# Attention with a feed-forward layer: the last value product of a head pair goes behind the next scores, and two waits become one

## The chip, the cores and the metric

The kernel runs on 8 cores of one Trainium2 chip. Each core takes one of the 8 batch entries and does the same program on it; nothing passes between the cores. The metric is the device time in microseconds of the slowest core. Engines are named as the profile names them: PE (TensorE, matrix products), ACT (ScalarE, activations), DVE (VectorE, element-wise work), POOL (GpSimd, here only issuing the loads of weights) and SP (SyncE, issuing stores).

## The reference

`x` is 8 x 2048 x 1024. Each layer input is normalised over its last axis.

```python
def _L0_attn_ref(x, Wq, Wk, Wv, Wp):          # 16 heads of 64
    scale = 1.0 / math.sqrt(K)
    q = (x @ Wq).reshape(B, N, H, K)
    k = (x @ Wk).reshape(B, N, H, K)
    v = (x @ Wv).reshape(B, N, H, V)
    scores = jnp.einsum('bnhk,bmhk->bhnm', q, k) * scale
    attn = jax.nn.softmax(scores, axis=-1)
    out = jnp.einsum('bhnm,bmhv->bnhv', attn, v).reshape(B, N, D)
    return x + out @ Wp

def _L0_ffn_ref(x, weight, aux_weight1, aux_weight2, bias):
    h = x @ weight @ aux_weight1 @ aux_weight2     # three einsums
    return jnp.tanh(h + bias)

x = x + _L0_attn_ref(_layernorm(x, axis=-1), ...)
x = x + _L0_ffn_ref(_layernorm(x, axis=-1), ...)
```

## The kernel before

A core works on the transposed entry: 1024 features in 8 tiles of 128 partitions, 2048 tokens along the free axis. First come the layer norm, the projections to queries (`qb`), keys (`kb`) and values (`vt`), and a bound for the exponent (`cbias`). All that lies ahead of 352 us in the profile and is not touched.

The attention loop (L844) has 512 steps: 4 chunks of 512 query tokens, in each 8 head pairs, in each pair 16 blocks of 128 keys (`m` is the block). A step treats both heads of the pair at once:

- **Scores**: `emit_qk` (L606), two matmuls at L611 and L615, one per head, each using half of the rows of the array. They write `sc0` or `sc1`, by the parity of the block.
- **Exponential**: ACT at L849, 128x1024, from `sc` to the probability slot `p_un[sl]`, also by parity. It waits for the scores (`qk_mark`) and for the matmuls that last read that slot (`den_slot`); both are marks of one semaphore, `s_te`, which PE raises. The names show as `S<-sc`.
- **PV and denominators**: `emit_pv_den` (L859), four matmuls at L865, L870 (values, into `pvs`) and L875, L878 (ones, into `dns`), accumulated over the 16 blocks. I call the four together the PV of a block. They wait for the block's exponential. At `m == 0` they also wait for DVE, which must have copied `pvs` and `dns` of the pair before (`pv_evac_mark`, `recip_mark`).

Engines work their instructions in the order in which they are written. The scores are written two steps ahead (`emit_lookahead`, L853): in step t stand the scores of step t+2, and they wait for the exponential of step t, whose slot they overwrite. In an ordinary step the scores of t+2 are written first and the PV of t second. At the last block of a pair (`m == NM - 1`, L883) it is the other way round.

At a pair's end DVE copies `pvs` (L893) and `dns` (L895) to SBUF. The reciprocal of the denominators is made on ACT, as Ln and then Exp (L900, L902); `_norm` writes them after the exponential of block 1 of the next pair. DVE multiplies (L908).

From the end of a chunk on, side work for that chunk is mixed into the steps of the next: the output projection `wp` (L633), layer-norm sums (L662), three projections (L759, L777), tanh (L790, which makes ACT load another table, as Ln then does again) and the final sum and stores. `budget` (L924) spreads these pieces evenly over the steps of a chunk; they are written at the end of a step. The first chunk has no such work; in the later ones, the first half has the norm and the first projections, the second half the others and tanh. The last chunk's own tail follows the loop, from 1204 us. Weights are loaded by POOL in quarters into two slots, each load waiting for the mark of the last matmul that read its slot.

Of the kernel before, what the change touches and what calls it, by code (L numbers as in the profile page):

```python
# [18 lines left out]
NM = N // 128  # L19
# [32 lines left out]
def build_program(upto=99, dbg=False):  # L52
# [19 lines left out]
    with ctx:  # L72
# [4 lines left out]
        vt = E(nc.sbuf_tensor("vt", [128, NT * D], BF16))  # L77
# [4 lines left out]
        ones64 = E(nc.sbuf_tensor("ones64", [128, 64], BF16))  # L82
# [17 lines left out]
        s_te = ESem(E(nc.semaphore("s_te")))  # L100
        s_gp = ESem(E(nc.semaphore("s_gp")))
        gp_mark = [0]
        s_ve = ESem(E(nc.semaphore("s_ve")))
# [82 lines left out]
        def preload_flush_kb(gate_mark):  # L186
            GP.wait_ge(s_te.h, gate_mark)
            for k in range(6):
                _fl_load(k)
# [374 lines left out]
        with nc.psum_tensor("sc0", [128, 1024], F32) as sc0, \  # L564
# [6 lines left out]
            exp_slot = [0, 0]  # L571
# [34 lines left out]
            def emit_qk(t):  # L606
                c, p, m = iters[t]
                sl = m % 2
                if exp_slot[sl]:
                    TE.wait_ge(s_se.h, exp_slot[sl])  # L610
                TE.matmul(scs[sl][:, 0:512],  # L611
                          kb[0:64, 2048 * p + 128 * m: 2048 * p + 128 * (m + 1)],
                          qb[0:64, 2048 * p + 512 * c: 2048 * p + 512 * (c + 1)],
                          start=True, stop=True, tile_position=(0, 0))
                ins = TE.matmul(scs[sl][:, 512:1024],  # L615
                                kb[64:128, 2048 * p + 128 * m: 2048 * p + 128 * (m + 1)],
                                qb[64:128, 2048 * p + 512 * c: 2048 * p + 512 * (c + 1)],
                                start=True, stop=True, tile_position=(64, 0))
                qk_mark[t] = s_te.inc(ins)
# [223 lines left out]
            emit_qk(1)  # L843
            for t, (c, p, m) in enumerate(iters):  # L844
                sl = m % 2
                SE.wait_ge(s_te.h, qk_mark.pop(t))
                if den_slot[sl]:
                    SE.wait_ge(s_te.h, den_slot[sl])
                ins = SE.activation(p_un[sl], scs[sl][:], AF.Exp,  # L849
                                    bias=cbias[:], scale=0.125)  # L850
                exp_slot[sl] = s_se.inc(ins)

                def emit_lookahead(t=t):  # L853
                    if t + 2 < len(iters):
                        emit_qk(t + 2)
                        if t + 2 == len(iters) - 2 * NM - 1:
                            preload_flush_kb(qk_mark[t + 2])

                def emit_pv_den(t=t, m=m, p=p, sl=sl):  # L859
                    TE.wait_ge(s_se.h, exp_slot[sl])  # L860
                    if m == 0 and pv_evac_mark:
                        TE.wait_ge(s_ve.h, pv_evac_mark)
                    if m == 0 and recip_mark:
                        TE.wait_ge(s_ve.h, recip_mark)
                    TE.matmul(pvs[0:64, :],  # L865
                              vt[:, 1024 * m + 128 * p: 1024 * m + 128 * p + 64],
                              p_un[sl][:, 0:512],
                              start=(m == 0), stop=(m == NM - 1), tile_position=(0, 0),
                              skip_group_check=True)
                    TE.matmul(pvs[64:128, :],  # L870
                              vt[:, 1024 * m + 128 * p + 64: 1024 * m + 128 * (p + 1)],
                              p_un[sl][:, 512:1024],
                              start=(m == 0), stop=(m == NM - 1), tile_position=(0, 64),
                              skip_group_check=True)
                    TE.matmul(dns[0:64, :], ones64[:], p_un[sl][:, 0:512],  # L875
                              start=(m == 0), stop=(m == NM - 1), tile_position=(0, 0),
                              skip_group_check=True)
                    ins = TE.matmul(dns[64:128, :], ones64[:], p_un[sl][:, 512:1024],  # L878
                                    start=(m == 0), stop=(m == NM - 1),
                                    tile_position=(0, 64), skip_group_check=True)  # L880
                    den_slot[sl] = s_te.inc(ins)

                if m == NM - 1:  # L883
                    emit_pv_den()
                    emit_lookahead()
                else:
                    emit_lookahead()
                    emit_pv_den()
                if m == NM - 1:
                    VE.wait_ge(s_te.h, den_slot[sl])  # L890
                    if ao_mult_mark:
                        VE.wait_ge(s_ve.h, ao_mult_mark)
                    pv_evac_mark = s_ve.inc(VE.tensor_copy(ao_un, pvs[:]))  # L893
                    VE.wait_ge(s_ve.h, pv_evac_mark)
                    dn_cp = s_ve.inc(VE.tensor_copy(dr, dns[:]))  # L895
                    recip_mark = dn_cp

                    def _norm(cp=c, pp=p, dncp=dn_cp):
                        SE.wait_ge(s_ve.h, dncp)
                        m1 = s_se.inc(SE.activation(dr, dr, AF.Ln, bias=0.0, scale=1.0))  # L900
                        SE.wait_ge(s_se.h, m1)
                        m1 = s_se.inc(SE.activation(dr, dr, AF.Exp, bias=0.0, scale=-1.0))  # L902
                        VE.wait_ge(s_se.h, m1)
                        while wp_q:
                            wp_q.pop(0)()
                        if cp > 0:
                            VE.wait_ge(s_te.h, st["wp_mm"])
                        mm = s_ve.inc(VE.tensor_mul(ao[:, 512 * pp:512 * (pp + 1)],  # L908
                                                    ao_un, dr))
                        if pp == NCH - 1:  # L910
                            ao_ready[cp] = mm
                            wp_q.extend(lambda j=j2: emit_wp_j(cp, j) for j2 in range(NCH))
                            work_q_done[0] = 0
                            work_q.extend(tail_thunks(cp, flush=(cp == NCC - 1)))
                            work_q_len[0] = len(work_q)
                        return mm

                    pending_norm.append(_norm)
                if pending_norm and m == 1:
                    ao_mult_mark = pending_norm.pop(0)()  # L920
                if wp_q and m in (2, 4, 6, 8, 10, 12, 14, 0):
                    wp_q.pop(0)()
                it_in_c = NM * p + m
                budget = (it_in_c + 1) * work_q_len[0] // (NM * NCH)  # L924
                while work_q and work_q_done[0] < budget:
                    work_q.pop(0)()
                    work_q_done[0] += 1
# [72 lines left out]
```

## Time and profile before

| | us |
|---|---|
| median of the timed runs | 1304.8 (1301.8 to 1307.79, 2 runs) |
| the profiled execution | 1304.84 |
| span of its slowest core, the one profiled | 1303.3 |
| spans of the 8 cores | 1295.8 to 1303.3 |
| PE busy | 990.4 (76%) |
| ACT busy | 724.3 (56%) |
| DVE busy | 415.7 (32%) |
| exponentials (L849), 512 | 550.3 |

Busy times are sums over stages with different limits. A timeline row gives the start, the duration and the engine, then in brackets how long the engine was idle before and which instruction ended the wait; rows of equal kind that follow each other closely are merged (x2). Two matmuls that run in different parts of the array have nearly the same start.

### The profile page before, as it was taken

To read this page: it belongs to the slowest core of one execution; us is meant where nothing else is said; L and a number is where in the kernel's file an instruction comes from. 1 tells how busy PE (TensorE), PEld (TensorE's weight loads), DVE (VectorE), ACT (ScalarE), POOL (GpSimd) and SP (SyncE) were. 2 spreads that over 40 slices of the span, in tenths; PEclk is the share of its full clock that TensorE was granted. 3 is DMA by queue.
4 is the path that set the end of the run, shared out by engine and by line. 5 is a ranking of instruction groups with operands and counts; after the bars stand their busy time and mean duration, and the time that the engine had idled before them with its cause. 6 is when DMAs were issued, how large, how long until landed. Compare 5 with 4: busy or idle time off the path is not lost.

```text
span 1303.3 us, 15517 instructions; the slowest of 8 cores (1295.8 to 1303.3 us)
## 1 busy us (share of the span) xinstructions
PE 990.4 (76%) x5185; PEld 334.4 (26%) x5185; DVE 415.7 (32%) x558; ACT 724.3 (56%) x702; POOL 66.8 (5%) x80
## 2 busy tenths in 40 slices
PE   2245977988677777787987778798878879977676
PEld 1111423444122222222222222232222223322222
DVE  3695024044601101234222123522222352222454
ACT  0122244200599997397677629866772986677202
POOL 2000000000000000100110010010001001111100
PEclk9765999999599999999998889999887999988878
DMA  9900000021000000501543350055334004592902
GB/s 234 184 2 0 1 1 1 1 33 20 13 1 1 1 1 1 65 1 16 66 58 57 65 65 2 1 66 68 62 65 65 1 1 52 72 159 53 151 1 65
DMA packets 98938, 57.67 MB, mean 44 GB/s; under 512 B 3624, under 2 KB 97840, under 8 KB 97840
## 3 DMA queue, kind: packets, MB, share of 16 engines
q0 software_dynamic: 79040, 39.85, 24.9%
q1 hardware_dynamic: 19824, 16.83, 4.4%
q8 instruction: 47, 0.77, 0.2%
q14 instruction: 27, 0.22, 0.1%
HBM read 88.12 MB, written 8.39 MB: 74 GB/s over the span
## 4 chain that ended last, share of the span: by engine, by line
PE 46%; ACT 17%; DVE 9%; issue 6%; DMA 2%; ACTq 0%; DVEq 0%; POOLq 0%
ACT S L849 14%; PE pvs L865 9%; PE sc L611 9%; PE dns L875 5%; PE lnps L759 4%; PE wps L759 4%; PE wps L633 2%; PE pva L453 2%; PE pvb L453 2%; PE lnps L777 2%; PE wps L777 2%; DMA wbuf<-wp 2%; PE lnps L633 2%; DVE tiny L527 1%; DVE S L893 1%
## 5 line engine op out<-in xcount | busy, mean ns | idle before, releaser
L849 ACT ACTIVATE S<-sc,cbias 128x1024 bf16<-128x1024 f32 x512 | 550.3, 1111 | 188.5 <-PE dns L878 170.3
L611 PE MATMUL sc<-qb,kb 64*128 64x512 bf16 x512 | 197.4, 387 | 118.6 <-ACT S L849 109.7
L865 PE MATMUL pvs<-S,vt 128*64 128x512 bf16 x512 | 209.4, 409 | 21.6 <-DVE S L895 17.1
L870 PE MATMUL pvs<-S,vt 128*64 128x512 bf16 x512 | 210.6, 411 | 0.0
L615 PE MATMUL sc<-qb,kb 64*128 64x512 bf16 x512 | 201.4, 395 | 0.0
L878 PE MATMUL dns<-S,ones 128*64 128x512 bf16 x512 | 198.8, 388 | 0.0
L875 PE MATMUL dns<-S,ones 128*64 128x512 bf16 x512 | 198.7, 388 | 0.0
L611 PEld LDWEIGHTS sc<-qb,kb 64*128 64x128 bf16 x512 | 47.2, 93 | 334.2 <-issue 334.2
L865 PEld LDWEIGHTS pvs<-S,vt 128*64 128x64 bf16 x512 | 54.7, 107 | 147.2 <-issue 146.6
L893 DVE COPY S<-pvs 128x512 f32<-128x512 f32 x32 | 22.1, 692 | 173.6 <-PE dns L878 173.6
L408 PE MATMUL pk<-S,vt 128*128 128x512 bf16 x256 | 56.9, 379 | 2.4 <-PEq L340 2.4
L507 ACT ACTIVATE S<-kb 128x2048 bf16<-128x2048 bf16 x8 | 15.1, 1906 | 77.6 <-PE tp L477 73.9
L139 POOL DMA_DIRECT2D wbuf<-w x36 | 31.4, 874 | 503.2 <-PE sc L615 409.2
L875 PEld LDWEIGHTS dns<-S,ones 128*64 128x64 bf16 x512 | 56.5, 110 | 0.6
L878 PEld LDWEIGHTS dns<-S,ones 128*64 128x64 bf16 x512 | 56.7, 111 | 0.0
L870 PEld LDWEIGHTS pvs<-S,vt 128*64 128x64 bf16 x512 | 54.7, 107 | 0.0
L279 PE MATMUL pq0a<-S,vt 128*128 128x512 bf16 x32 | 14.9, 620 | 45.7 <-ACT S L271 45.7
L633 PE MATMUL wps<-S,wbuf 128*128 128x512 bf16 x104 | 33.7, 483 | 19.5 <-DMA wbuf<-wp 14.1
L615 PEld LDWEIGHTS sc<-qb,kb 64*128 64x128 bf16 x512 | 47.2, 93 | 0.0
L790 ACT ACTIVATE S<-S,bias_pp_sb 128x512 bf16<-128x512 bf16 x32 | 23.1, 722 | 42.0 <-DVE S L785 41.9
L329 PE MATMUL pj<-S,vt 128*128 128x512 bf16 x192 | 43.3, 390 | 3.9 <-ACT qb L296 3.9
L417 ACT CAST kb<-pk 128x1024 bf16<-128x1024 f32 x16 | 16.2, 1012 | 49.1 <-PE pk L408 49.1
(159 smaller groups left out, 1157.3 us busy)
## 6 DMA issues: line engine op xcount, KB each, us to landing
wbuf<-w POOLq DMA_DIRECT2D x36, 512.0 KB, 6.1
xr<-x SPq DMA_DIRECT2D x4, 2048.0 KB, 23.9
out<-xr SPq DMA_DIRECT2D x128, 64.0 KB, 1.7
wbuf<-wp POOLq DMA_DIRECT2D x14, 512.0 KB, 6.5
vt<-w POOLq DMA_DIRECT2D x8, 512.0 KB, 21.6
vt<-wq POOLq DMA_DIRECT2D x4, 512.0 KB, 31.5
vt<-wk POOLq DMA_DIRECT2D x4, 512.0 KB, 48.1
wbuf<-wv POOLq DMA_DIRECT2D x4, 512.0 KB, 30.4
```

The costliest lines, as they stand in the source:

```text
L408: ins = TE.matmul(pj[sl][:, 512 * n2:512 * (n2 + 1)], wsl[:, i, 128 * jj:128 * (jj + 1)], S_ap[:, 2048 * i + 1024 * hf + 512 * n2: 2048 * ...
L453: ins = TE.matmul(pvh[h][:, 512 * n2:512 * (n2 + 1)], wsl[:, i, 128 * jj:128 * (jj + 1)], S_ap[:, 2048 * i + 1024 * h + 512 * n2: 2048 * i ...
L611: TE.matmul(scs[sl][:, 0:512], kb[0:64, 2048 * p + 128 * m: 2048 * p + 128 * (m + 1)], qb[0:64, 2048 * p + 512 * c: 2048 * p + 512 * (c + 1)],
L615: ins = TE.matmul(scs[sl][:, 512:1024], kb[64:128, 2048 * p + 128 * m: 2048 * p + 128 * (m + 1)], qb[64:128, 2048 * p + 512 * c: 2048 * p ...
L633: ins = TE.matmul(acc[:], wsl[:, i, 128 * jj:128 * (jj + 1)], ao[:, 512 * i:512 * (i + 1)], start=(i == 0), stop=(i == NCH - 1))
L759: ins = TE.matmul(acc[:], wsl[:, i, 128 * jj:128 * (jj + 1)], rhs_of(i), start=(i == 0), stop=(i == NCH - 1))
L777: ins = TE.matmul(acc[:], wsl[:, i, 128 * jj:128 * (jj + 1)], h2st[:, 512 * i:512 * (i + 1)], start=(i == 0), stop=(i == NCH - 1))
L849: ins = SE.activation(p_un[sl], scs[sl][:], AF.Exp, bias=cbias[:], scale=0.125)
L865: TE.matmul(pvs[0:64, :], vt[:, 1024 * m + 128 * p: 1024 * m + 128 * p + 64], p_un[sl][:, 0:512], start=(m == 0), stop=(m == NM - 1), tile ...
L870: TE.matmul(pvs[64:128, :], vt[:, 1024 * m + 128 * p + 64: 1024 * m + 128 * (p + 1)], p_un[sl][:, 512:1024], start=(m == 0), stop=(m == NM ...
L875: TE.matmul(dns[0:64, :], ones64[:], p_un[sl][:, 0:512], start=(m == 0), stop=(m == NM - 1), tile_position=(0, 0), skip_group_check=True)
L878: ins = TE.matmul(dns[64:128, :], ones64[:], p_un[sl][:, 512:1024], start=(m == 0), stop=(m == NM - 1), tile_position=(0, 64), skip_group_ ...
```

## The change

In every step, the last block of a pair included, the scores of step t+2 are now written ahead of the PV of step t; the two inner functions are gone and their bodies stand in the loop. And where ACT had two waits ahead of an exponential, it has one, for the larger of the two marks.

```diff
-                SE.wait_ge(s_te.h, qk_mark.pop(t))
+                qm = qk_mark.pop(t)
                 if den_slot[sl]:
-                    SE.wait_ge(s_te.h, den_slot[sl])
+                    SE.wait_ge(s_te.h, max(qm, den_slot[sl]))
+                else:
+                    SE.wait_ge(s_te.h, qm)
                 ins = SE.activation(p_un[sl], scs[sl][:], AF.Exp,
                                     bias=cbias[:], scale=0.125)
                 exp_slot[sl] = s_se.inc(ins)
-
-                def emit_lookahead(t=t):
-                    if t + 2 < len(iters):
-                        emit_qk(t + 2)
...
-                def emit_pv_den(t=t, m=m, p=p, sl=sl):
-                    TE.wait_ge(s_se.h, exp_slot[sl])
...
-                if m == NM - 1:
-                    emit_pv_den()
-                    emit_lookahead()
-                else:
-                    emit_lookahead()
-                    emit_pv_den()
+                if t + 2 < len(iters):
+                    emit_qk(t + 2)
+                    if t + 2 == len(iters) - 2 * NM - 1:
+                        preload_flush_kb(qk_mark[t + 2])
+                TE.wait_ge(s_se.h, exp_slot[sl])
...
```

PE's order at the end of the first pair, before: `sc1` is the scores of block 1 of the next pair, `sc0` behind it those of block 2, and the first PV that waits for s_ve (DVE's semaphore) too is that of block 0.

```order
L865 MATMUL pvs<-S,vt 64x512 [waits s_se]
L870 MATMUL pvs<-S,vt 64x512
L875 MATMUL dns<-S,ones64 64x512
L878 MATMUL dns<-S,ones64 64x512
L611 MATMUL sc1<-qb,kb 128x512 [waits s_se]
L615 MATMUL sc1<-qb,kb 128x512
L611 MATMUL sc0<-qb,kb 128x512 [waits s_se]
L615 MATMUL sc0<-qb,kb 128x512
L865 MATMUL pvs<-S,vt 64x512 [waits s_se,s_ve]
```

The same place in the changed kernel:

```order
L611 MATMUL sc1<-qb,kb 128x512 [waits s_se]
L615 MATMUL sc1<-qb,kb 128x512
L863 MATMUL pvs<-S,vt 64x512 [waits s_se]
L868 MATMUL pvs<-S,vt 64x512
L873 MATMUL dns<-S,ones64 64x512
L876 MATMUL dns<-S,ones64 64x512
L611 MATMUL sc0<-qb,kb 128x512 [waits s_se]
L615 MATMUL sc0<-qb,kb 128x512
L863 MATMUL pvs<-S,vt 64x512 [waits s_se,s_ve]
```

The PV of block 15 has moved behind the scores of block 1 of the next pair. Between it and the PV that waits for DVE there is now one scores pair, before there were two.

PE's order where the third pair of a second half ends, in the second chunk, before; here the side work of the step (a piece of a projection, L777) follows:

```order
L865 MATMUL pvs<-S,vt 64x512 [waits s_se]
L870 MATMUL pvs<-S,vt 64x512
L875 MATMUL dns<-S,ones64 64x512
L878 MATMUL dns<-S,ones64 64x512
L611 MATMUL sc1<-qb,kb 128x512 [waits s_se]
L615 MATMUL sc1<-qb,kb 128x512
L777 MATMUL wps<-S,wbuf 128x512 [waits d_w0,s_ve]
L777 MATMUL wps<-S,wbuf 128x512 x7
L611 MATMUL sc0<-qb,kb 128x512 [waits s_se]
L615 MATMUL sc0<-qb,kb 128x512
```

And in the changed kernel:

```order
L611 MATMUL sc1<-qb,kb 128x512 [waits s_se]
L615 MATMUL sc1<-qb,kb 128x512
L863 MATMUL pvs<-S,vt 64x512 [waits s_se]
L868 MATMUL pvs<-S,vt 64x512
L873 MATMUL dns<-S,ones64 64x512
L876 MATMUL dns<-S,ones64 64x512
L777 MATMUL wps<-S,wbuf 128x512 [waits d_w0,s_ve]
L777 MATMUL wps<-S,wbuf 128x512 x7
L611 MATMUL sc0<-qb,kb 128x512 [waits s_se]
L615 MATMUL sc0<-qb,kb 128x512
```

The same two groups have changed places; the side work stays behind both. This happens at 31 places, one for every pair but the last. The orders of DVE, ACT, POOL and SP are the same in both kernels, but for the line numbers.

## Rows read from the trace of the kernel before

**Rows 1.** Windows, slowest core: length, busy time by engine, PEclk, DMA share, GB/s

```profile
352.00:357.00 5.00, 4.07 (x18) 0.87 (x18) 0.00 (x0) 3.73 (x4) 0.00 (x0) 0.50 0.00 0
352.00:514.00 162.00, 124.80 (x782) 34.62 (x780) 16.33 (x24) 148.21 (x147) 0.00 (x0) 0.98 0.00 1
709.00:714.00 5.00, 3.37 (x22) 1.05 (x22) 2.08 (x3) 4.73 (x6) 0.00 (x0) 1.00 0.23 59
714.00:719.00 5.00, 2.91 (x14) 0.65 (x16) 0.69 (x1) 4.14 (x5) 0.00 (x0) 0.71 0.18 52
```

**Rows 2.** Timeline over the end of the first head pair

```profile
369.49 2.12 ACT L849 ACTIVATE S<-sc,cbias 128x1024 bf16<-128x1024 f32 x2 [0.19 <-PE dns L878]
...
370.75 0.37 PE L611 MATMUL sc<-qb,kb 64*128 64x512 bf16 x1 [0.36 <-ACT S L849]
...
371.07 0.40 PE L865 MATMUL pvs<-S,vt 128*64 128x512 bf16 x1
...
371.32 0.38 PE L878 MATMUL dns<-S,ones 128*64 128x512 bf16 x1
...
371.76 0.38 PE L865 MATMUL pvs<-S,vt 128*64 128x512 bf16 x1
...
371.80 2.17 ACT L849 ACTIVATE S<-sc,cbias 128x1024 bf16<-128x1024 f32 x2 [0.19 <-PE dns L878]
...
372.31 0.39 PE L615 MATMUL sc<-qb,kb 64*128 64x512 bf16 x1
372.49 0.69 DVE L893 COPY S<-pvs 128x512 f32<-128x512 f32 x1 [21.36 <-PE dns L878]
...
373.28 0.69 DVE L895 COPY S<-dns 128x512 f32<-128x512 f32 x1
374.06 0.63 ACT L900 ACTIVATE S<-S 128x512 f32<-128x512 f32 x1
...
374.12 0.38 PE L865 MATMUL pvs<-S,vt 128*64 128x512 bf16 x1 [0.67 <-ACT S L849]
...
375.32 2.10 ACT L849 ACTIVATE S<-sc,cbias 128x1024 bf16<-128x1024 f32 x2
```

**Rows 3.** Timeline at the start of the first chunk, PE

```profile
354.78 0.60 PE L615 MATMUL sc<-qb,kb 64*128 64x512 bf16 x1
355.31 0.63 PE L865 MATMUL pvs<-S,vt 128*64 128x512 bf16 x1
...
356.31 0.60 PE L611 MATMUL sc<-qb,kb 64*128 64x512 bf16 x1
```

**Rows 4.** Who waited for L895: whole; 352 to 516; 516 to 640; 750 to 875

```profile
  PE pvs L865: 17.1, 19
...
  PE pvs L865: 5.2, 7
...
  PE pvs L865: 3.8, 4
...
  PE pvs L865: 4.1, 4
```

**Rows 5.** Timeline, end of the third pair of a second half

```profile
709.01 0.69 DVE L895 COPY S<-dns 128x512 f32<-128x512 f32 x1
709.78 1.28 ACT L900 ACT_TABLE_LOAD   x1
...
713.58 0.37 PE L611 MATMUL sc<-qb,kb 64*128 64x512 bf16 x1 [1.63 <-ACT S L849]
```

**Rows 6.** Timeline, ends of a second and of a first pair of second halves

```profile
677.46 0.69 DVE L895 COPY S<-dns 128x512 f32<-128x512 f32 x1
...
680.10 1.28 ACT L900 ACT_TABLE_LOAD   x1
...
884.46 1.90 PE L759 MATMUL lnps<-qb,wbuf 128*128 128x512 bf16 x8
886.29 0.39 PE L611 MATMUL sc<-qb,kb 64*128 64x512 bf16 x1
```

**Rows 7.** Who waited for whom: engine, line, waited for, us in total, times, longest

```profile
ACT S L849 <- PE dns L878: 170.3, 179, 25.1
```

More of the change, by code:

```diff
@@ L851, in build_program @@
                 exp_slot[sl] = s_se.inc(ins)
-                def emit_lookahead(t=t):
-                    if t + 2 < len(iters):
-                        emit_qk(t + 2)
-                        if t + 2 == len(iters) - 2 * NM - 1:
-                            preload_flush_kb(qk_mark[t + 2])
-                def emit_pv_den(t=t, m=m, p=p, sl=sl):
-                    TE.wait_ge(s_se.h, exp_slot[sl])
[L861 to L881, printed above, removed]
@@ L883, in build_program @@
-                if m == NM - 1:
-                    emit_pv_den()
-                    emit_lookahead()
-                else:
-                    emit_lookahead()
-                    emit_pv_den()
+                if t + 2 < len(iters):
[3 more added lines that the diff above has]
+                TE.wait_ge(s_se.h, exp_slot[sl])
+                if m == 0 and pv_evac_mark:
+                    TE.wait_ge(s_ve.h, pv_evac_mark)
@@ new lines, in build_program @@
+                if m == 0 and recip_mark:
+                    TE.wait_ge(s_ve.h, recip_mark)
+                TE.matmul(pvs[0:64, :],
+                          vt[:, 1024 * m + 128 * p: 1024 * m + 128 * p + 64],
+                          p_un[sl][:, 0:512],
+                          start=(m == 0), stop=(m == NM - 1), tile_position=(0, 0),
+                          skip_group_check=True)
+                TE.matmul(pvs[64:128, :],
+                          vt[:, 1024 * m + 128 * p + 64: 1024 * m + 128 * (p + 1)],
+                          p_un[sl][:, 512:1024],
+                          start=(m == 0), stop=(m == NM - 1), tile_position=(0, 64),
+                          skip_group_check=True)
@@ L889, in build_program @@
+                TE.matmul(dns[0:64, :], ones64[:], p_un[sl][:, 0:512],
+                          start=(m == 0), stop=(m == NM - 1), tile_position=(0, 0),
+                          skip_group_check=True)
+                ins = TE.matmul(dns[64:128, :], ones64[:], p_un[sl][:, 512:1024],
+                                start=(m == 0), stop=(m == NM - 1), tile_position=(0, 64),
+                                skip_group_check=True)
+                den_slot[sl] = s_te.inc(ins)
                 if m == NM - 1:
```

## The prediction

> **What bounds the kernel now.** The window table comes first [rows 1]. The first attention chunk (352 to 514 us) keeps ACT busy for 148.21 of 162.00 us, at a granted TensorE clock of 0.98: there the exponentials set the pace. Later stages carry the feed-forward work on PE as well. So the same delay can cost something in one stage and nothing in another, and the places have to be read one by one.
>
> I then read the timeline over the end of the first head pair [rows 2]. A head pair has 16 key blocks; I call its last two 14 and 15, and n0, n1, n2 the first of the next pair. What to see, in order: exp 15 is the second of the two at 369.49 and ends at 369.49 + 2.12 = 371.61; it lets PV 15 start at 371.76. After PV 15, PE starts the scores of n1 (372.31). DVE waits for PV 15, starts its first copy at 372.49, and ends its second at 373.28 + 0.69 = 373.97. Two engines stand behind that second copy: ACT's Ln at L900 starts at 374.06, PE's PV n0 at 374.12. Exp n2, at 375.32, has no idle time on its row: it follows Ln and the second Exp directly. So the chain over a pair's end is exp 15, PV 15, copy, copy, Ln, Exp, exp n2.
>
> **The change, part by part.** The scores of n1 are put ahead of PV 15 at every pair's end but the last, 31 of 32 places. The matmuls are the same in number, so PE gets no more to do; the order on DVE, ACT and POOL stays.
>
> What it removes: nothing that I can find on the path. Exp n1 is the only consumer of the moved scores. It needs them, and also PV 15, because blocks of one parity share a probability slot. Whichever of the two PE does last sets it free, at nearly the same time. In block 14 the scores start at 370.75 and the denominators end at 371.32 + 0.38 = 371.70, 0.95 us; at the pair's end PV 15 starts at 371.76 and the scores of n1 end at 372.31 + 0.39 = 372.70, 0.94 us [rows 2]. Exp n1 wins and loses nothing.
>
> What it adds: PV 15 starts later by what a scores pair holds PE. In block 14 that is 371.07 - 370.75 = 0.32 us [rows 2]. The same step at the start of the chunk, where the granted clock is 0.50 (the level of 1.2 GHz) [rows 1], takes 355.31 - 354.78 = 0.53 us [rows 3]. I take 0.32, since the pair ends lie nearly all at the upper level, and keep 0.53 for the upper bound. DVE's copies, Ln, PV n0 and exp n2 then all come 0.32 us later, where nothing else is late.
>
> Where it counts. The list of who waited for the second copy names PE's PV 19 times, 17.1 us in all: 7 in the first chunk, 4 in the first half of the second, and 4 in each of the other two chunks, whose lists read the same [rows 4]. The first pair's end is not among the 7, but its PV n0 starts 0.15 us behind the copy all the same [rows 2]; that makes 20. PE's wait there is 17.1 / 19 = 0.90 us on average, and ACT starts Ln 0.09 us after the copy. Both engines move, so no slack further on takes the delay back, and transfers issued on PE's marks move along: 20 x 0.32 = 6.4 us.
>
> The other 11 changed places lie in the second halves of the three later chunks. At the third place of such a half (3 of them) ACT loads a table at 709.78, right behind the copy that ends at 709.70, then does Ln, and PE later waits 1.63 us for exp n2 [rows 5]: 3 x 0.32 = 1.0 us. At the first place (3) eight projection matmuls of 1.90 us start at 884.46, and the scores behind them (886.29) have no idle time [rows 6]: PE is covered for longer than exp n2 would be late. Cost 0; bare, it would be 1.0 us. At the other 5 ACT is late by itself: at the second place its table load at 680.10 comes with no wait for DVE, two microseconds after the copy [rows 6]. Cost 0; bare, 5 x 0.32 = 1.6 us.
>
> ACT's two waits ahead of each exponential become one, on the larger mark of the same semaphore. Except at n1 the smaller mark is that of the scores, passed long before PV lets ACT go. The trace doesn't show the wait itself, so I bound it. Exp n0 starts 0.10 us after the denominators' end (371.80 against 371.70) with two waits, Ln 0.09 us after its copy with one [rows 2]: 0.01 us at the 179 exponentials that waited for PE [rows 7], 1.8 us. At the other end, half of the 0.10 us is the second wait: 0.05 x 179 = 9.0 us. I take 0, close to the first, since a passed wait can be dealt with while the other is still open. As a cost the bounds are -9.0 and 0.
>
> The Trainium skill (Perfetto Trace Analysis, "Sequencer-only Instruction") says that the reported time of such an instruction leaves out its wait, and that the sequencer fetches the next one only afterwards. By that rule the first wait's decoding lies ahead of the second one and not behind it; the sum would stay as it is. No row here shows a wait instruction.
>
> Sum: 6.4 + 1.0 + 0 + 0 = 7.4 us. The profiled execution took 1304.84 us (span 1303.3), which is also the median of the timed runs, 1304.8. Forecast: 1304.8 + 7.4 = 1312.2 us, 0.6% slower. A measurement of this kernel tells about 2% from no change (26 us), so this counts as the same.
>
> **The rivals.**
>
> Absorbed: after the first chunk PE's feed-forward work sets the pace and makes the 0.32 us up again, so that only the first chunk pays: 8 x 0.32 = 2.6 us, 1307.4 us. For it: the covered places of rows 6. Against it: at 12 later places PE itself waits for the copy [rows 4].
>
> Faster, by the waits: if a second wait costs half of the 0.10 us, 9.0 us are won and 7.4 lost, 1303.2 us. Exponentials are freed by PE 179 times, and it decides for faster once a wait is worth more than 7.4 / 179 = 0.041 us. With the absorbed case beside it, 1304.8 + 2.6 - 9.0 = 1298.4 us. Against it: 0.10 with two waits, 0.09 with one [rows 2].
>
> Slower, by the clock: PE's wait ahead of PV n0 grows from 0.90 to 1.22 us. Behind the wait of 1.63 us the granted clock fell: 709 to 714 at 1.00 with PE busy 3.37 of 5 us, 714 to 719 at 0.71 [rows 1, 5], which is 2.9 us at the lower level (0.29 x 5 / 0.5). There a block takes 356.31 - 354.78 = 1.53 us [rows 3] against half of 371.80 - 369.49, 1.15 us [rows 2]: a quarter of the stretch is lost. At all 31 places: 31 x 2.9 x 0.25 = 22.5 us, with the 7.4 above 1334.7 us, slower by 2.3%. It decides from the point at which the longer waits themselves pull the clock down. Against it: the first chunk holds 0.98 over its eight gaps of some 0.7 us [rows 1, 4].
>
> The Trainium skill (TensorE: Matmul & The Clock Gate, Part 1) ties the clock to how busy PE has lately been, and so speaks against a change that lengthens PE's waits. The fall behind 714 in rows 1 agrees with it; by that rule alone the time would be that of this rival.
>
> That the change does nothing is not likely: PE's order differs at 31 places.
>
> **How the numbers follow.** Forecast 0.65; absorbed 0.15; faster by the waits 0.12, nearly all of it within 2%; clock 0.03; anything else 0.05. The bounds: below, 1298.4 us; above, all 31 places at 0.53 us give 16.4, 1321.2 us. Of these I leave out a tenth on each side, which with timed runs 6 us apart gives 1302 to 1318 us. Faster by over 2% needs waits far dearer than any row: 0.01. Slower by over 2% is the clock case: 0.03. The same: 0.96.
>
> **What would show it.** Against the end of exp 15, PV 15 should start 0.47 us late instead of 0.15, with the scores of n1 in its old place. PE's wait for the second copy should go from 17.1 us to some 23.5, and a pair of the first chunk take 0.32 us longer. Exp n1 and the blocks inside a pair (2.31 us for two) stay. If PV 15 comes late but the copies do not, my chain is wrong; if the pairs grow in the first chunk and not in the first halves of the others, the delay is absorbed; if two blocks inside a pair take less than 2.31 us, the waits were worth something; if the granted clock of the first chunk falls below 0.98, the clock case holds.

## The result, and the profile after

The changed kernel took 1313.15 us (median), the kernel before 1305.05 us on the same chips. The ratio is 1.0059, with a 95% interval of 1.0045 to 1.0073: 5.9 to 9.5 us slower, 7.7 us by the ratio. Three of the 13 timed runs of the changed kernel, at 1348 to 1407 us, had the cores of one die at a lower granted clock, as some of the kernel before have too; the ratio leaves such runs out. The forecast was 1312.2 us, 7.4 us slower.

The timeline of the changed kernel over the end of the first head pair, slowest core, answers to [rows 2]; the core has reached its loop 2.3 us later:

```profile
373.81 0.37 PE L611 MATMUL sc<-qb,kb 64*128 64x512 bf16 x1
...
374.13 0.40 PE L863 MATMUL pvs<-S,vt 128*64 128x512 bf16 x1
...
374.37 0.38 PE L876 MATMUL dns<-S,ones 128*64 128x512 bf16 x1
374.86 0.69 DVE L884 COPY S<-pvs 128x512 f32<-128x512 f32 x1 [21.50 <-PE dns L876]
...
375.66 0.69 DVE L886 COPY S<-dns 128x512 f32<-128x512 f32 x1
376.44 0.63 ACT L891 ACTIVATE S<-S 128x512 f32<-128x512 f32 x1 [0.47 <-DVE S L886]
376.49 0.38 PE L863 MATMUL pvs<-S,vt 128*64 128x512 bf16 x1 [1.03 <-DVE S L886]
```

The scores of n1 stand first, PV 15 follows after 374.13 - 373.81 = 0.32 us, and behind PV 15 everything has its old distance: 0.11 us to the first copy, 0.80 to the second, 0.09 to Ln, 0.15 to PV n0. What changed is the idle time in the brackets: ACT now waits 0.47 us ahead of Ln, PE 1.03 instead of 0.67.

The list of who waited for the second copy (L886 now, L895 in [rows 4]) shows the same over the whole run:

```profile
  PE pvs L863: 25.3, 22
  ACT S L891: 12.8, 23
  ACT L891: 2.7, 4
```

PE waits 25.3 us at 22 places, where it was 17.1 at 19; the prediction had put it at some 23.5. Exp n1 was to win and lose nothing; it comes 1.01 us behind exp n0 in the first chunk where it was 1.06 (the part on the waits comes back to this).

Counting from one pair's first exponential to the next pair's, the steady pairs of the first chunk went from 19.72 to 20.04 us in the median of the 8 cores. The pairs in the first halves of the later chunks with no fall of the clock in them went from 28.62 to 28.94 us (the fourth), from 19.91 to 20.23 (the first), each 0.32.

But a part of the first chunk lost more. The windows of the changed kernel, the same columns as [rows 1]:

```profile
475.00:480.00 5.00, 2.74 (x16) 0.85 (x18) 2.08 (x3) 4.36 (x6) 0.00 (x0) 0.89 0.00 0
480.00:485.00 5.00, 4.49 (x26) 0.95 (x22) 0.00 (x0) 3.55 (x5) 0.00 (x0) 0.77 0.00 0
```

and ACT's timeline over it:

```profile
476.65 0.63 ACT L891 ACTIVATE S<-S 128x512 f32<-128x512 f32 x1 [0.54 <-DVE S L886]
...
480.85 1.11 ACT L851 ACTIVATE S<-sc,cbias 128x1024 bf16<-128x1024 f32 x1 [0.84 <-PE dns L876]
482.39 2.12 ACT L851 ACTIVATE S<-sc,cbias 128x1024 bf16<-128x1024 f32 x2 [0.42 <-PE dns L876]
484.70 2.12 ACT L851 ACTIVATE S<-sc,cbias 128x1024 bf16<-128x1024 f32 x2 [0.19 <-PE dns L876]
...
497.88 0.63 ACT L891 ACTIVATE S<-S 128x512 f32<-128x512 f32 x1 [0.54 <-DVE S L886]
```

The granted clock fell to its lower level (1.2 GHz) behind the pair's end, ACT waited 0.84 and 0.42 us for PE instead of 0.19, and the step from Ln to Ln is 497.88 - 476.65 = 21.23 us. The fall is there, at the same point of the chunk, on seven of the eight cores; the eighth has three falls elsewhere in the chunk. Before, two of the eight cores had one at all. The prediction had named a granted clock below 0.98 in the first chunk as the sign of its clock case. The same window as in [rows 1], on the profiled core of the changed kernel:

```profile
352.00:514.00 162.00, 122.83 (x760) 33.80 (x760) 15.58 (x25) 143.13 (x142) 0.00 (x0) 0.97 0.00 1
```

It has 0.97, so by the letter the sign is there; what it is worth is worked out below.

### The profile page after: what moved, and what is told of

It reads as the page before. It is cut to its first block, busy times and chain, and to the rows that moved or that the text cites. A ratio compares the mean times of both kernels' runs of the same rounds, so it can differ in the third digit from the quotient of the medians.

```text
span 1311.5 us, 15007 instructions; the slowest of 8 cores (1298.6 to 1311.5 us)
## 1 busy us (share of the span) xinstructions
PE 998.2 (76%) x5185; PEld 333.9 (25%) x5185; DVE 415.7 (32%) x558; ACT 724.2 (55%) x702; POOL 66.8 (5%) x80
## 4 chain that ended last, share of the span: by engine, by line
PE 43%; ACT 19%; DVE 9%; issue 6%; DMA 2%; DVEq 0%; ACTq 0%; POOLq 0%
ACT S L851 16%; PE sc L611 8%; PE pvs L863 8%; PE dns L873 5%; PE lnps L759 4%; PE wps L759 4%; PE pva L453 2%; PE pvb L453 2%; PE wps L633 2%; PE lnps L777 2%; PE lnps L633 2%; DMA wbuf<-wp 2%; PE wps L777 1%; DVE tiny L527 1%; DVE S L886 1%
## 5 line engine op out<-in xcount | busy, mean ns | idle before, releaser
L611 PE MATMUL sc<-qb,kb 64*128 64x512 bf16 x512 | 200.7, 392 | 117.0 <-ACT S L851 107.7
L863 PE MATMUL pvs<-S,vt 128*64 128x512 bf16 x512 | 213.2, 416 | 25.3 <-DVE S L886 25.3
L868 PE MATMUL pvs<-S,vt 128*64 128x512 bf16 x512 | 213.9, 418 | 0.0
L615 PE MATMUL sc<-qb,kb 64*128 64x512 bf16 x512 | 204.8, 400 | 0.0
L876 PE MATMUL dns<-S,ones 128*64 128x512 bf16 x512 | 202.7, 396 | 0.0
L873 PE MATMUL dns<-S,ones 128*64 128x512 bf16 x512 | 202.6, 396 | 0.0
```

The costliest lines, as they stand in the source:

```text
L611: TE.matmul(scs[sl][:, 0:512], kb[0:64, 2048 * p + 128 * m: 2048 * p + 128 * (m + 1)], qb[0:64, 2048 * p + 512 * c: 2048 * p + 512 * (c + 1)],
L615: ins = TE.matmul(scs[sl][:, 512:1024], kb[64:128, 2048 * p + 128 * m: 2048 * p + 128 * (m + 1)], qb[64:128, 2048 * p + 512 * c: 2048 * p ...
L863: TE.matmul(pvs[0:64, :], vt[:, 1024 * m + 128 * p: 1024 * m + 128 * p + 64], p_un[sl][:, 0:512], start=(m == 0), stop=(m == NM - 1), tile ...
L868: TE.matmul(pvs[64:128, :], vt[:, 1024 * m + 128 * p + 64: 1024 * m + 128 * (p + 1)], p_un[sl][:, 512:1024], start=(m == 0), stop=(m == NM ...
L873: TE.matmul(dns[0:64, :], ones64[:], p_un[sl][:, 0:512], start=(m == 0), stop=(m == NM - 1), tile_position=(0, 0), skip_group_check=True)
```

## The experiments

In the table, "open pairs" are the 19 whose time should grow (the first chunk without its first pair, and the first halves of the later chunks without the pair that begins the chunk): their summed time and, of it, the time at the lower clock level, both means over the cores of the profiled execution. "First-chunk pair" is a pair with no fall of the clock.

| kernel | ratio to before (95%) | first-chunk pair, us | open pairs, us | at the lower level, us |
|---|---|---|---|---|
| before | | 19.72 | 422.7 | 4.7 |
| the changed kernel | 1.0059 (1.0045 to 1.0073) | 20.04 | 431.7 | 14.5 |
| one wait only | 0.9993 (0.9981 to 1.0005) | 19.71 | 422.9 | 5.5 |
| new order only | 1.0081 (1.0048 to 1.0114) | 20.04 | 431.7 | 14.5 |
| scores twice, ahead | 1.0075 (1.0060 to 1.0090) | 20.26 | 433.6 | 7.7 |
| scores twice, behind | 0.9993 (0.9977 to 1.0009) | 19.71 | 422.9 | 5.1 |
| denominators first, old order | 0.9945 (0.9924 to 0.9966) | 19.44 | 418.8 | 5.5 |
| denominators first, new order | 1.0031 (1.0015 to 1.0046) | 19.68 | 429.6 | 19.6 |
| last wait last | 0.9928 (0.9903 to 0.9953) | 19.45 | 416.6 | 0.0 |
| both, old order | 0.9909 (0.9892 to 0.9927) | 19.39 | 415.8 | 0.0 |
| all reciprocals on DVE | 1.0110 (1.0094 to 1.0126) | 19.25 | 456.1 | 42.7 |
| both, and some reciprocals on DVE | 0.9733 (0.9705 to 0.9761) | 18.98 | 412.9 | 0.0 |
| the same in the new order | 0.9787 (0.9759 to 0.9814) | 19.31 | 417.8 | 4.3 |

**The two parts of the change, each alone.** One kernel is that of before with this edit, the other is the changed kernel with it undone:

```diff
-                SE.wait_ge(s_te.h, qk_mark.pop(t))
+                qm = qk_mark.pop(t)
                 if den_slot[sl]:
-                    SE.wait_ge(s_te.h, den_slot[sl])
+                    SE.wait_ge(s_te.h, max(qm, den_slot[sl]))
+                else:
+                    SE.wait_ge(s_te.h, qm)
```

> The kernel before with only the two waits of ACT merged into one; the order of PE is that of before. Theory (the order is the price, the waits are free): ratio to before 1.000, two blocks inside a pair 2.31 us, a pair of the first chunk 19.73 us. Rival (the merged wait wins a little, and the moved PV loses more than 0.32 us a place): 1 to 9 us faster than before, ratio 0.993 to 0.999.

> The changed kernel with two waits of ACT again; PE has the new order. Theory: as the changed kernel, ratio to before 1.006 (plus 7 to 8 us), a pair of the first chunk 20.04 us. Rival (the merged wait wins a little): slower than the changed kernel by 1 to 9 us, ratio 1.007 to 1.013.

Measured: 0.9993 with one wait alone, 1.0081 with the order alone. The first interval holds 1, the second holds the whole change's 1.0059. A first-chunk pair is 19.71 us in the one and 20.04 in the other. The order is the price; the merged wait is not seen in the time. Its rival, a second wait worth 0.05 us at 179 exponentials (0.7% of the run), lies outside the interval. The second run alone would not decide: 1.0081 lies in its rival's range of 1.007 to 1.013, and its interval holds the theory's 1.006 too; the first one does.

**The same extra work of PE, ahead of PV 15 and behind it.** The scores of n1 are made twice at every changed place, once in each order:

```diff
 # the changed kernel
                 if t + 2 < len(iters):
                     emit_qk(t + 2)
+                    if m == NM - 1:
+                        emit_qk(t + 2)
 # the kernel before
                 if m == NM - 1:
                     emit_pv_den()
                     emit_lookahead()
+                    if t + 2 < len(iters):
+                        emit_qk(t + 2)
```

> The changed kernel, with the scores of n1 made twice ahead of PV 15 (the same product again into the same place: 62 more matmuls). Theory (what stands between exp 15 and PV 15 is paid at the 20 open places): a first-chunk pair 20.36 us, again 0.32 more, 6.4 us slower than the changed kernel and 14 us slower than before, ratio 1.011; where the granted clock falls more often with PE's longer idle time, a little more or less. Rival (only the changed order as such costs, or only the falls of the clock do): a first-chunk pair stays 20.04 us, ratio 1.006.

> The kernel before, with the scores of n1 made twice behind PV 15: the same 62 more matmuls as in the kernel above, but off the chain. Theory: hidden in PE's wait for the copies, a first-chunk pair 19.72 us as before; only places where PE has no idle time (some 6 to 11) pay 0.32 us each: 2 to 3.5 us slower than before, ratio 1.0015 to 1.003. Rival (PE's work counts wherever it stands): a first-chunk pair 20.04 us, ratio 1.006 or more.

Ahead of PV 15 the second pair of scores is paid for, though with 0.22 us and not the 0.32 expected (20.26 against 20.04), and the ratio is 1.0075, not 1.011. The timeline of that kernel shows why:

```profile
395.81 0.37 PE L611 MATMUL sc<-qb,kb 64*128 64x512 bf16 x1
...
396.03 0.37 PE L611 MATMUL sc<-qb,kb 64*128 64x512 bf16 x1
...
396.35 0.40 PE L865 MATMUL pvs<-S,vt 128*64 128x512 bf16 x1
...
397.15 0.69 DVE L886 COPY S<-pvs 128x512 f32<-128x512 f32 x1 [16.53 <-PE dns L878]
```

From scores to scores are 396.03 - 395.81 = 0.22 us, from scores to PV 0.32. The tenth between them goes with the step from one kind of matmul to the other; what it consists of was not tried. Behind PV 15 the same 62 matmuls cost nothing that can be measured, where 2 to 3.5 us were expected:

```profile
394.23 0.39 PE L611 MATMUL sc<-qb,kb 64*128 64x512 bf16 x1
394.45 0.38 PE L611 MATMUL sc<-qb,kb 64*128 64x512 bf16 x1
...
394.97 0.37 PE L611 MATMUL sc<-qb,kb 64*128 64x512 bf16 x1
...
396.05 0.63 ACT L902 ACTIVATE S<-S 128x512 f32<-128x512 f32 x1
396.10 0.38 PE L865 MATMUL pvs<-S,vt 128*64 128x512 bf16 x1 [0.74 <-ACT S L849]
```

The second scores at 394.45 end before exp n0 frees the scores of n2 (394.97), and PE still waits 0.74 us. It is nearly the limit, though: exp n1 has to wait for the second scores and comes 1.28 us behind exp n0 instead of 1.06, which uses up the 0.16 us that ACT was idle ahead of Ln. So it isn't how much PE does that counts at a pair's end, but what stands ahead of PV 15. The pair whose end PE covers with a projection (the sixth of a chunk) grew from 30.17 to 30.39 us, the 0.22 again, where before and after the change it is 30.17 and 30.18: there the amount counts and the order doesn't.

The kernel with the scores ahead shows one thing more. It has the longer chain and the longer wait of PE ahead of PV n0, 1.28 us in a first-chunk pair against 1.07, and yet only 7.7 us of its open pairs lie at the lower level, against 14.5 in the changed kernel. None of that is in the first chunk, on any core. Its open pairs should be 19 x 0.22 = 4.2 us longer and are 1.9 us longer.

**The denominators copied first.** In either order of PE:

```diff
-                    pv_evac_mark = s_ve.inc(VE.tensor_copy(ao_un, pvs[:]))
-                    VE.wait_ge(s_ve.h, pv_evac_mark)
                     dn_cp = s_ve.inc(VE.tensor_copy(dr, dns[:]))
                     recip_mark = dn_cp
+                    VE.wait_ge(s_ve.h, dn_cp)
+                    pv_evac_mark = s_ve.inc(VE.tensor_copy(ao_un, pvs[:]))
...
+                        VE.wait_ge(s_ve.h, pvcp)
                         mm = s_ve.inc(VE.tensor_mul(ao[:, 512 * pp:512 * (pp + 1)],
                                                     ao_un, dr))
```

> The changed kernel, with DVE copying the denominators ahead of the values, so that the Ln of ACT waits for one copy only. Theory (the price is paid on ACT: PV 15, copies, Ln, Exp, exp n2): the denominators' copy now ends some 0.4 us before exp n1, so Ln follows exp n1 directly, and the 0.32 us are no longer seen there; exp n2 is held by the PV of n0 by 0.1 us at most. Expected: 1.5 to 2 us slower than the next kernel (the same copies with the old order), about 1302 us. Rival (the price is the wait of PE ahead of PV n0): still 6.4 us slower than the next kernel, about 1308 us or more.

> The kernel before, with DVE copying the denominators ahead of the values. Theory (ACT's chain sets the pair's end): Ln starts directly behind exp n1, 0.25 us sooner (0.16 us of idle time and 0.09 us of overlap) at 20 places: 5 us faster than before, ratio 0.996, a first-chunk pair 19.48 us. Rival (PE's wait for both copies sets it): ratio 1.000, a first-chunk pair 19.73 us.

The old order won as expected: a pair of 19.44 us, 0.28 less than before, ratio 0.9945. The new order missed both theories. Its first-chunk pair is 0.24 us longer than the old order's, where mine said 0.1 at most and the rival 0.32, and in all it is 13 us slower by the medians, 11 by the ratios. Timeline of the new order with the denominators first, on one of its cores:

```profile
416.21 0.69 DVE L884 COPY S<-dns 128x512 f32<-128x512 f32 x1 [16.54 <-PE dns L876]
...
417.01 0.69 DVE L887 COPY S<-pvs 128x512 f32<-128x512 f32 x1
417.15 0.62 ACT L891 ACTIVATE S<-S 128x512 f32<-128x512 f32 x1
...
417.95 0.38 PE L863 MATMUL pvs<-S,vt 128*64 128x512 bf16 x1 [1.17 <-ACT S L891]
```

Ln is free of the copies, as the theory had it: the denominators' copy ends at 416.90, Ln starts at 417.15 behind exp n1. But PV n0 starts 417.95 - 417.70 = 0.25 us behind the second copy, not 0.15 [rows 2]. Swapping the copies has swapped which of PE's two waits on DVE is met last: now the first, and the second, long passed, is gone through behind it. I had left that tenth out. Exp n2 now hangs on PV n0: it comes 3.54 us behind exp n0 in the new order and 3.32 in the old one, which is 0.22 of the 0.24 us by which the pairs differ. The open pairs are 10.8 us longer than in the old order. About 5.3 of that is what their pairs with no fall of the clock differ by (0.24 to 0.33 us each); the rest goes with 19.6 us at the lower level instead of 5.5, the most of the runs with Ln and Exp on ACT.

**The last wait last.** That a passed wait costs 0.10 us if it stands behind the last one says that the kernel before has such waits too. Its own rows bear it out: DVE's first copy starts 0.11 us behind the first pair's denominators, where it has only one wait, and 0.18 behind all others, where one more follows. This edit of the kernel before, without and with the denominators first:

```diff
-                SE.wait_ge(s_te.h, qk_mark.pop(t))
-                if den_slot[sl]:
-                    SE.wait_ge(s_te.h, den_slot[sl])
+                SE.wait_ge(s_te.h, max(qk_mark.pop(t), den_slot[sl]))
...
-                        TE.wait_ge(s_ve.h, pv_evac_mark)
-                    if m == 0 and recip_mark:
-                        TE.wait_ge(s_ve.h, recip_mark)
+                        TE.wait_ge(s_ve.h, max(pv_evac_mark, recip_mark))
...
-                    VE.wait_ge(s_te.h, den_slot[sl])
                     if ao_mult_mark:
                         VE.wait_ge(s_ve.h, ao_mult_mark)
+                    VE.wait_ge(s_te.h, den_slot[sl])
                     pv_evac_mark = s_ve.inc(VE.tensor_copy(ao_un, pvs[:]))
-                    VE.wait_ge(s_ve.h, pv_evac_mark)
                     dn_cp = s_ve.inc(VE.tensor_copy(dr, dns[:]))
```

> The kernel before with the waits put in order alone (values copied first as before): DVE's wait for its old product ahead of that for PV 15, no wait between the copies, one wait of PE and of ACT. Theory (a passed wait behind the last one, and a wait between two copies, lie on the chain): DVE's first copy starts 0.10 us instead of 0.18 us behind the denominators' end, the second 0.61 us behind the first instead of 0.79; Ln starts up to 0.25 us sooner, till exp n1 binds; a first-chunk pair 19.45 to 19.5 us, the fourth pairs of the first halves 28.39 us; in all about as fast as with the denominators first, ratio 0.991 to 0.995. Rival (only the order of the two copies did it): a first-chunk pair 19.7 us, ratio 0.999.

> The kernel before with the denominators copied first, and with no passed wait behind the one that comes last: one wait of PE on DVE ahead of PV n0 instead of two, DVE's wait for its old product ahead of that for PV 15, no wait between the two copies, one wait of ACT. Theory (a passed wait that stands behind the last one costs 0.06 to 0.10 us): DVE's first copy starts 0.11 us behind the denominators' end instead of 0.18, PV n0 0.15 us behind the second copy instead of 0.25; a first-chunk pair 19.44 us, since ACT sets it; at the fourth places of the first halves 28.45 us instead of 28.72; in all 1 to 3 us faster than with the denominators first alone. Rival (passed waits are free anywhere): same as with the denominators first alone, 28.72 us there.

Both held, the second with a little more than expected: 0.9928 and 0.9909, first-chunk pairs of 19.45 and 19.39 us, and 28.39 us for the fourth pair of a first half (28.72 with the denominators first alone). Timeline with the values first:

```profile
392.19 0.38 PE L874 MATMUL dns<-S,ones 128*64 128x512 bf16 x1
...
392.68 0.69 DVE L889 COPY S<-pvs 128x512 f32<-128x512 f32 x1 [15.92 <-PE dns L874]
...
393.28 0.68 DVE L890 COPY S<-dns 128x512 f32<-128x512 f32 x1
394.06 0.63 ACT L895 ACTIVATE S<-S 128x512 f32<-128x512 f32 x1
394.11 0.38 PE L861 MATMUL pvs<-S,vt 128*64 128x512 bf16 x1 [0.47 <-ACT S L847]
```

The first copy is back at 392.68 - 392.57 = 0.11 us, and the second starts 0.60 us behind it instead of 0.79. The Trainium skill (VectorE: DVE Perf Modes, "The DRAIN you can't avoid") reports the same total for a row of copies with and without a semaphore between them, says "the semaphore costs nothing extra here", and adds that a next instruction that is not held starts earlier. For these two copies this last part is what counts: without the wait they are 0.19 us closer. The two gains on DVE, 0.19 and 0.07 us, make up 0.26 of the 0.27 us by which the first-chunk pair is shorter. PV n0 starts 0.15 us behind the second copy as before, so the merged wait of PE brings nothing where the copies stand in this order; with the denominators first it takes the 0.25 back to 0.15. PE's wait ahead of PV n0 is 0.47 us in the first chunk now, and no core has a fall of the clock in any open pair.

With both edits exp n1, Ln, Exp and exp n2 stand back to back at every pair's end of the first chunk, on all eight cores: the trace has no idle time of ACT ahead of Ln or of exp n2. There ACT's own work is all that is left of the chain.

**The reciprocal on DVE.** The next thing on the chain is Ln and Exp:

```diff
-                        SE.wait_ge(s_ve.h, dncp)
-                        m1 = s_se.inc(SE.activation(dr, dr, AF.Ln, bias=0.0, scale=1.0))
-                        SE.wait_ge(s_se.h, m1)
-                        m1 = s_se.inc(SE.activation(dr, dr, AF.Exp, bias=0.0, scale=-1.0))
-                        VE.wait_ge(s_se.h, m1)
+                        VE.wait_ge(s_ve.h, dncp)
+                        m1 = s_ve.inc(VE.reciprocal(dr, dr))
+                        VE.wait_ge(s_ve.h, m1)
```

> The kernel before, with the reciprocal of the denominators made on DVE by one instruction, and Ln and Exp of ACT gone. Theory (ACT's part of the chain binds at a pair's end): exp n2 no longer stands behind Ln and Exp but behind the PV of n0, whose end is 0.48 us ahead of it: a first-chunk pair 19.24 us, and with some less at the other places 8 to 12 us faster than before, ratio 0.991 to 0.994. Rival (ACT's Ln and Exp hide behind PE's wait): ratio 1.000. What may spoil it: DVE's own time for a reciprocal of 128x512, not in any trace so far, if it holds up the side work of the later chunks.

The first-chunk pair came out at 19.25 us, as the theory had it (19.24). The whole did not: 1.1% slower. Two groups of instructions of this kernel (busy us, mean ns of one, then idle time ahead of them):

```profile
L900 DVE RECIPROCAL S<-S 128x512 f32<-128x512 f32 x32 | 107.1, 3347 | 1.1
...
L722 ACT ACT_TABLE_LOAD x3 | 3.8, 1283 | 3.0 <-DVE vtmp L702 3.0
```

And its windows over a first half and the second half behind it, the columns of [rows 1]:

```profile
553.00:635.00 82.00, 62.24 (x345) 17.41 (x346) 41.56 (x55) 55.15 (x53) 1.75 (x2) 0.92 0.10 12
635.00:743.00 108.00, 94.77 (x540) 29.88 (x538) 39.31 (x45) 73.70 (x74) 8.76 (x10) 0.98 0.47 67
```

One reciprocal takes DVE 3.35 us. In the first halves (the first of the two windows) DVE makes what the matmuls of the layer-norm sums read, and a reciprocal ahead of it in DVE's queue holds PE up. A reciprocal, and the longest such wait in this window behind it, 2.87 us:

```profile
575.32 3.35 DVE L900 RECIPROCAL S<-S 128x512 f32<-128x512 f32 x1
...
580.55 0.38 PE L662 MATMUL lnps<-vtmp,ones 128*128 128x512 bf16 x1 [2.87 <-DVE vtmp L657]
```

PE's busy time falls to 62.24 of 82 us, from 68.18 in the kernel before, and the open pairs take 33 us more, with 42.7 us of them at the lower level. In the second halves (the second window) it is the other way round: 247.2 us in all three against 267.8, because without Ln ACT need not load its table anew behind every tanh. Tanh and Ln took 19 such loads of 1.28 us before, now tanh and the norm's Ln take 7. With the loads the fall of the clock behind them goes too: the second window has a granted clock of 0.98, and 0.94 in the kernel before. How much each of the two brings was not separated. So the reciprocal belongs on DVE in part only; this is the kernel with both edits above, with:

```diff
+                        if (cp == 0 and pp < NCH - 1) or pp in (4, 5, 6):
+                            VE.wait_ge(s_ve.h, dncp)
+                            m1 = s_ve.inc(VE.reciprocal(dr, dr))
+                            VE.wait_ge(s_ve.h, m1)
+                        else:
...
```

> The kernel with the denominators copied first and the last wait last, and with the reciprocal on DVE (one instruction, 3.35 us each in the run where DVE made all of them) only where DVE has room: inside the first chunk and in the last three norms of each later chunk's steps; elsewhere Ln and Exp of ACT as before. Theory (the run with all reciprocals on DVE lost 33 us in the first halves to DVE and won 20 us in the second halves and 0.47 us a pair in the first chunk): a first-chunk pair 18.96 us, the second halves together about 248 us instead of 266, first halves of the later chunks unchanged; 1271 to 1275 us, ratio 0.974 to 0.977. Rival (the second halves' gain hangs on the reciprocals of the first halves too, as it is the same engine's table that changes): second halves stay above 260 us, ratio 0.988.

> The kernel above in the new order of PE (scores of n1 ahead of PV 15). Theory: now the PV of n0 alone stands between the copies and exp n2, so the moved PV is paid in full: a first-chunk pair 19.28 us instead of 18.96, 0.32 us at 19 or 20 places, 6 to 9 us slower than the kernel above. Rival (the order costs only through ACT's Ln, which is gone in the first chunk): 18.96 us in the first chunk.

Measured: 1271.22 us, ratio 0.9733 (0.9705 to 0.9761), 2.7% faster than the kernel before; second halves 245.7 us, first halves as without reciprocals on DVE. It is the fastest version of this study. Its timeline in the first chunk:

```profile
394.45 0.68 DVE L891 COPY S<-pvs 128x512 f32<-128x512 f32 x1
395.05 3.34 DVE L896 RECIPROCAL S<-S 128x512 f32<-128x512 f32 x1
395.27 0.38 PE L861 MATMUL pvs<-S,vt 128*64 128x512 bf16 x1 [0.48 <-ACT S L847]
...
396.00 1.11 ACT L847 ACTIVATE S<-sc,cbias 128x1024 bf16<-128x1024 f32 x1 [0.72 <-PE dns L874]
```

ACT now waits 0.72 us for PV n0 itself. In the new order this kernel takes 1278.92 us, 7.7 us more, and its first-chunk pair 19.31 us instead of 18.98. With no Ln in the chain of the first chunk the 0.32 us are still paid, so they are not a matter of ACT's Ln but of whatever follows the copies.

The 19 or 20 places of the expectation did not come out. In the first halves of the later chunks, where Ln is still on ACT, it starts right behind exp n1 in both orders, and exp n2 is not late at all (3.37 us behind exp n0 in the first pair of a half, in both). What the moved PV costs there comes up later in the pair and differs from pair to pair: 0, 0.22, 0.33 and 0.28 us; what carries it was not traced. The open pairs together grew by 4.9 us; the rest of the 7.7 lies outside them.

## Why the prediction was right

**The price of a place.** 0.32 us, from the step between scores and PV in [rows 2], is what the changed kernel shows at each place with no fall of the clock: 19.72 to 20.04 us, 19.91 to 20.23, 28.62 to 28.94. Every other distance of the chain stayed. That the size of a place is what a scores pair holds PE, and not something that goes with the new order as such, is shown by the scores made twice: 0.22 us more ahead of PV 15, nothing behind it.

**The number of places.** 20 open places: the median pair grew at the 19 expected ones that can be read, and behind the last pair of the first chunk exp n2 is late by the same 0.33 us, though the pair after it, which waits for weights, doesn't show it. At the first place of each second half the projection covers it, as said: exp n2 is 0.21 us late (4.21 us behind exp n0 against 4.00) and exp n4 no longer is, but for 0.08 us in the second chunk. The pairs there went from 30.18 to 30.25 us once and stayed within 30.17 and 30.18 twice.

**The third places of the second halves** were put at 0.32 us each, and that term failed, though not where I would have looked. Exp n2 is late by what was said: 5.20 us behind exp n0 against 4.87 (median of the cores). It is still so at n5, 11.18 against 10.85, and at n7 it is gone in the second chunk (16.79 against 16.87) and nearly so in the third (16.81 against 16.77), while in the fourth 0.23 us are left. Between them stand eight projection matmuls. Before, and in the changed kernel, both on core 5 in the second chunk:

```profile
719.68 3.46 PE L777 MATMUL lnps<-S,wbuf 128*128 128x512 bf16 x8
```

```profile
726.64 2.60 PE L777 MATMUL lnps<-S,wbuf 128*128 128x512 bf16 x8
```

The fall of the clock behind the table loads [rows 1] ends sooner in the work, and less of the eight matmuls' time lies at the lower level. These two rows are the extremes: over the cores the eight took 2.69 to 3.46 us before and 2.60 to 2.76 after in this chunk, and the medians of the three chunks fell by 0.41, 0.29 and 0.09 us. The three pairs together (the last one up to the last exponential) took 90.5 us before and 90.3 after, so the forecast's 1.0 us for them is not seen. The price was right there and the term wrong: the prediction looked no further than exp n2.

**The waits at nothing.** Right for the sum: the ratio of that part alone is 0.9993. The reason held as well: inside a pair an exponential starts 0.10 us behind the denominators' end with two waits and with one, and two blocks take 2.31 us. The runs sharpened it: a passed wait is free ahead of the last one, and costs when it stands behind. Exp n1 shows both. Its late mark was that of the scores, with the other wait behind it; with one wait it starts 1.29 us behind exp n0 instead of 1.35 where the second half of a chunk begins. ACT then waits for the copies, so that it brings nothing.

**The clock.** I gave it 0.03 as a case that decides the whole, and left its small form out of the sum. The new order, with its longer waits, does bring falls: 14.5 us at the lower level in the open pairs instead of 4.7. The open pairs grew by 431.7 - 422.7 = 9.0 us; 19 x 0.32 = 6.1 of it is the chain, and the other 2.9 us go with 9.8 us at the lower level, 0.3 us lost for each, near the quarter that I had worked out. That PE's waits bring them fits the totals: the order alone has the same 14.5 us, and with PE's waits cut by 0.27 us at most places there is no fall in any open pair. All ten falls of the first chunk come some 5 us behind a pair's first exponential, right behind these waits. But the length of the wait alone doesn't decide, and what does is open. In the first chunk, PE's wait and the number of falls over the eight cores are 1.07 us and 10 in the changed kernel, 1.28 us and none with the scores twice ahead; in the old order 0.74 us and 2 before, 0.74 us and 7 with one wait only, 0.84 us and none with the denominators first. Nor is it settled why the first chunk's fall comes at one point on seven cores. With the order alone it is there on four, and a pair later on three.

**The sum.** 7.4 us was forecast and 7.7 measured, and that it is so close is luck: 1.0 us was put on the third places and is not seen, and 2.9 us of the clock were left out. Over the profiled executions the loop grew by 6.7 us in the mean of the cores: 9.0 in the open pairs, less 1.2 in the second halves and 1.3 in the pairs that begin a chunk, the rest before the second pair. These last two can't be told from nothing. The pairs that begin a chunk wait for weights and differ by 3 us and more from core to core, and between the kernel before and the one with one wait only, both in the old order, they differ by 2.1 us. The second halves are 266.6, 267.5 and 267.6 us in the three kernels with the new order and the values copied first, and 267.8, 268.2 and 267.0 in the three with the old.

**The rivals.** Absorbed: the first halves of the later chunks grew by the same 0.32 us as the first chunk. Faster by the waits: no. Slower by the clock: falls do come with the new order, but the 2.9 us they go with are an eighth of the 22.5 that this rival had for them. That figure was also read from a fall seen in part: behind 714 to 719 us at 0.71 the kernel before has 719 to 724 at 0.61, another 3.9 us at the lower level, so the fall was 6.8 us long and not 2.9.

## What to carry to other kernels

Where one engine feeds a chain over other engines (PV, copy, Ln, Exp, next exponential), what counts is what stands ahead of the feeding instruction in its queue, not how much the engine does; the same work directly behind it was free here, up to the idle time that stood there. Look at such a place for the wait that is met last and put it last, and drop a wait that nothing needs. Here that won 0.7%, as much as the order of PE was worth; by the distances most of it is the dropped wait between the two copies (0.19 us a pair) and the rest DVE's reordered wait (0.07 us). The merged waits won nothing where the last one already stood last. And an engine's spare time is a matter of the stage: the reciprocal that cost 1.1% when DVE took all of them won 1.8%, against the same kernel without it, when DVE took those for which it had time.

## What the runs showed of the hardware that I had not expected

- A wait that is already met costs about 0.10 us on PE (0.25 against 0.15 us from copy to matmul), 0.07 on DVE (0.18 against 0.11) and 0.06 on ACT (1.35 against 1.29), if it stands behind the one that is met last; ahead of it, nothing was seen.
- Two DVE copies of 128x512 start 0.60 us apart without a wait between them and 0.79 us with one.
- A scores pair holds PE for 0.22 us ahead of another scores pair and for 0.32 ahead of a PV; where the tenth comes from was not tried.
- A DVE reciprocal of 128x512 takes 3.35 us, a copy of that size 0.69.
- The granted clock of the first chunk falls now and then though PE's longest wait there is about 1.1 us, once in 20 us. Of the open pairs 14.5 us of 432 lie at the lower level with that wait, 4.7 us of 423 with 0.74, none with 0.47 (waits of the first chunk). It is no plain matter of the length: with a wait of 1.28 us and a doubled scores pair ahead of it the first chunk had no fall.
